# Reciprocals and scaling of attention sums by pairs of groups, and a new order of TensorE work in the last two groups

**Profile.** One profiled execution on the slowest core, in us unless ns is written; L12 is line 12 of the kernel. 1 busy time (PEld: TensorE's weight loads), 2 busy tenths in 40 slices (PEclk: granted clock), 3 DMA queues, 4 the chain that ended last, 5 costly groups with the idle time before them and its releaser, 6 DMA issues.

```text
span 368.7 us, 6695 instructions
## 1 busy us (share of the span) xinstructions
PE 352.3 (96%) x2531; PEld 239.0 (65%) x2531; DVE 274.2 (74%) x374; ACT 250.3 (68%) x328; POOL 201.6 (55%) x282
## 2 busy tenths in 40 slices
PE   7999997899999999999998999999999999999895
PEld 7889786899999999999972333344443443444233
DVE  3996673535538786867558999999999999999424
ACT  1656673756758474665736878787878978788790
POOL 3105746083563327262234557896788959868530
PEclk9999999999999999999999999999999999999999
DMA  7469969976976457653116214082441617110011
GB/s 241 149 267 330 347 232 308 390 268 201 255 249 191 151 178 224 205 172 110 37 48 171 59 56 120 3 174 60 121 112 47 142 45 175 58 46 18 1 60 58
DMA packets 35820, 56.03 MB, mean 152 GB/s; under 512 B 3982, under 2 KB 22748, under 8 KB 35788
## 3 DMA queue, kind: packets, MB, share of 16 engines
q1 hardware_dynamic: 27328, 34.54, 27.9%
q0 software_dynamic: 7232, 19.87, 19.9%
q10 hardware_dynamic: 1228, 1.19, 1.0%
HBM read 37.37 MB, written 17.83 MB: 150 GB/s over the span
## 4 chain that ended last, share of the span: by engine, by line
PE 83%; DVE 6%; ACT 3%; DMA 3%; issue 2%; POOL 2%; SPq 0%; ACTq 0%; DVEq 0%; POOLq 0%
PE ps L1114 14%; PE ps L1401 14%; PE ps L1116 13%; PE ps L1115 13%; PE ps L1269 10%; PE ps L1383 10%; PE ps L1109 5%; DVE negm L988 2%; PE ps L1104 2%; DMA parts_scratch<-parts 2%; ACT probs L805 2%; PE ps L1418 1%; DMA xd_even<-slots_scratch 1%; POOL acc L598 1%; POOL xn L595 1%
## 5 line engine op out<-in xcount | busy, mean ns | idle before, releaser
L988 DVE TENSOR_REDUCE negm<-ps 128x2 f32<-128x1024 f32 x128 | 150.0, 1212 | 12.0 <-PE ps L1269 10.6
L805 ACT ACTIVATE probs<-ps 128x1024 f32<-128x1024 f32 x128 | 127.3, 1024 | 30.9 <-PE ps L1383 29.2
L463 POOL TENSOR_TENSOR wo_l<-raw_wo,wo_h 128x1024 fp32r<-128x1024 f32 x16 | 38.6, 2414 | 68.4 <-ACT wo_h L690 68.3
L1014 DVE TENSOR_TENSOR hidden<-g,hidden 128x640 fp32r<-128x640 f32 x32 | 31.9, 1001 | 47.7 <-ACT hidden L761 47.7
L1401 PE MATMUL ps<-probs,vslot 128*32 128x512 f32 (+1 forms) x584 | 66.7, 528 | 0.3 <-ACT probs L805 0.3
L1269 PE MATMUL ps<-stack 48*128 48x512 f32 x256 | 56.9, 451 | 1.8 <-DVE negm L988 1.3
L1383 PE MATMUL ps<-stack 50*128 50x512 f32 x256 | 58.2, 461 | 0.4 <-ACT probs L805 0.3
L1383 PEld LDWEIGHTS ps<-stack 50*128 50x128 f32 x256 | 23.3, 183 | 42.5 <-DVE negm L988 20.7
L502 POOL DMA_DIRECT2D stack<-parts_scratch x96 | 49.1, 523 | 0.4 <-PE ps L1116 0.4
L1114 PE MATMUL ps<-xdT_h,wi_h 128*128 128x320 f32 x128 | 40.4, 315 | 2.8 <-ACT hidden L761 2.3
L1269 PEld LDWEIGHTS ps<-stack 48*128 48x128 f32 x256 | 23.4, 184 | 27.7 <-ACT probs L805 17.2
(11 more groups left out here) (161 smaller groups left out, 608.1 us busy)
## 6 DMA issues: line engine op xcount, KB each, us to landing
stack<-parts_scratch POOLq DMA_DIRECT2D x96, 128.0 KB, 3.4
raw_wi<-in_L_ffn_wi SPq DMA_DIRECT2D x16, 512.0 KB, 4.8
raw_wo<-in_L_ffn_wo SPq DMA_DIRECT2D x16, 512.0 KB, 4.7
parts_scratch<-parts SPq DMA_DIRECT2D x16, 512.0 KB, 7.1
slots_scratch<-zeros POOLq DMA_DIRECT2D x1, 2560.0 KB, 10.1
acc<-in_L_attn_hidden_states SPq DMA_DIRECT2D x4, 512.0 KB, 5.3
expert_rows_scratch<-y_rows SPq DMA_DIRECT2D x8, 256.0 KB, 2.1
out<-acc SPq DMA_DIRECT2D x3, 512.0 KB, 3.6
```

What stands on the lines that cost most here:

```text
L463: pool.tensor_tensor(piece(k, wi_l, wo_l), piece(k, raw_wi, raw_wo), piece(k, wi_h, wo_h).bitcast(F32), ALU.subtract).then_inc(w_lo[k], 1)
L805: act.activation(probs[:, st, HP * pr:HP * pr + HP, :], ps[:, 2 * slot:2 * slot + 2, :], ACT.Exp, scale=SCALE).then_inc(s_exp, 1)
L988: dve.tensor_reduce(negm[:, g % 2, c:HG * TB:8], ps[:, slot:slot + 2, :], AX_X, ALU.max, negate=True).then_inc(s_red, 1)
L1014: dve.tensor_tensor(hidden[:, tiles, LOW, :], g32[:, j % 2, :, :], hidden[:, tiles, HIGH, :].bitcast(F32), ALU.subtract).then_inc(s_gl, 1)
```

**Timings so far.**

| what | value |
|---|---|
| median of three runs | 371.05 us (370.04 to 371.85) |
| profiled execution: its own time / span of its trace | 370.4 us / 368.7 us |
| busy: PE, PEld | 352.3 us (96%), 239.0 us (65%) |
| busy: DVE, ACT, POOL | 274.2 us (74%), 250.3 us (68%), 201.6 us (55%) |
| granted clock of PE | 0.999 |
| `reduce_max`, 128 of them | 150.0 us busy, 1212 ns each |
| exponentials, 128 of them | 127.3 us busy, 1024 ns each |
| weighing matmuls, 584 | 66.7 us busy |
| chain that ended last, by engine | PE 83%, DVE 6%, ACT 3%, DMA 3%, POOL 2%, issue 2% |
| 240 to 340 us of the span: DVE busy in each 20 us | 19.2 to 19.3 us |

**Computes.**

```python
def block(x):                                # x: 4 x 512 x 256, float32
    xn = layernorm(x)
    qkv = xn @ Wqkv.T + b                    # 16 heads of 16 columns
    scores = einsum('bthd,bshd->bhts', q, k) / sqrt(16)
    ctx = einsum('bhts,bshd->bthd', softmax(scores), v)
    attn = ctx @ out_w.T + out_b
    # top-1 of 8 experts, 320 slots each: gelu(rows @ wi) @ wo, weighted by the gate
    return x + attn + experts(xn)
```

**Modification.** Memory is laid out anew so that the turned rows of both groups of a pair are kept. `turn_out` of an even group only transposes; that of an odd group transposes and then inverts the sums of both groups in one reciprocal. `normalise` scales both groups in one operation, once a pair. The wait of `turn_out` for the scaled context comes once a pair. `turn_context` moves from behind the third reduction (c = 2) to behind the fourth (c = 3). In the last two groups, PE's turn of group 15's maxima moves from ahead of scores 2 and 3 of group 14 to behind them, and the first score of group 15 moves ahead of the weighing of group 14's third block (st = 2). The last even group keeps a reciprocal and a scaling of its own.

```diff
-            def normalise(g):
-                u = g % 2
-                pool.wait_ge(s_rs, g + 1)
-                if u == 0 and g > 1:
-                    pool.wait_ge(s_cT, g // 2)
-                cols = slice(u * HD, (u + 1) * HD)
-                pool.tensor_tensor(ctx_sb[:, :, cols], turned[:, :, cols], rsum[:, u].unsqueeze(2).to_broadcast([P, S // 32, HD]),
-                                   ALU.mult).then_inc(s_ctx, 1)
+            def normalise(q):
+                pool.wait_ge(s_rs, q + 1)
+                if q > 0:
+                    pool.wait_ge(s_cT, q)
+                pool.tensor_tensor(ctx_sb[:].rearrange("p b (u c) -> p u b c", u=2), values_of_pair,
+                                   rsum[:].unsqueeze(3).to_broadcast([P, 2, S // 32, HD]), ALU.mult).then_inc(s_ctx, 1)
...
                 if u == 0 and g > 0:
-                    normalise(g - 1)
+                    normalise(p - 1)
...
-                if u == 1:
-                    normalise(g - 1)
+                if g == GROUPS - 1:
+                    normalise_last()
...
             def turn_out(g):
-                u = g % 2
+                q, u = divmod(g, 2)
                 dve.wait_ge(s_pv, TB * g + TB)
-                if g > 0:
-                    dve.wait_ge(s_ctx, g)
-                dve.transpose(turned[:].rearrange("p b c -> p (b c)"), ps[:, 6, :]).then_inc(s_pt, 1)
-                dve.wait_ge(s_pt, g + 1)
-                sums = turned[:, :, 0] if u else turned[:, :, HD]
-                dve.reciprocal(rsum[:, u], sums).then_inc(s_rs, 1)
+                if q > 0:
+                    dve.wait_ge(s_ctx, q)
+                dve.transpose(turned_rows(u), ps[:, 6, :]).then_inc(s_pt, 1)
+                if u == 1:
+                    dve.wait_ge(s_pt, g + 1)
+                    dve.reciprocal(rsum[:], sums_of_pair).then_inc(s_rs, 1)
...
-                    if g > 1 and g % 2 == 0 and c == 2:
+                    if g > 1 and g % 2 == 0 and c == 3:
                         turn_context(g // 2 - 1)
...
             for g in (MAXED, GROUPS - 1):
-                pe.wait_ge(d_mrow[g % 2], 64 * (g // 2) + 64)
-                scores(g, 0)
+                if g == MAXED:
+                    pe.wait_ge(d_mrow[g % 2], 64 * (g // 2) + 64)
+                    scores(g, 0)
                 scores(g, 1)
                 weigh(g - 1, TB - 1)
-                if g == MAXED:
-                    pe.wait_ge(s_prj, 2 * PAIRS - 5)
-                    pe.wait_ge(s_mev, g + 1)
-                    turn_max(g + 1)
                 for st in range(TB - 1):
                     scores(g, 2 * st + 2)
                     scores(g, 2 * st + 3)
+                    if g == MAXED and st == 0:
+                        pe.wait_ge(s_prj, 2 * PAIRS - 5)
+                        pe.wait_ge(s_mev, g + 1)
+                        turn_max(g + 1)
                     if g == MAXED and st == TB - 2:
                         pe.wait_ge(s_mev, g + 2)
                         project(PAIRS - 3, 1)
+                        pe.wait_ge(d_mrow[(g + 1) % 2], 64 * ((g + 1) // 2) + 64)
+                        scores(g + 1, 0)
                     if g == MAXED:
                         weigh(g, st)
```

More of the change, by code:

```diff
@@ L149, in transformer_block @@
         assert at <= r_weights + 2 * KT * (2 * D + VG) * 4
-        turned, at = place("turned", [P, S // 32, 32], F32, r_weights)
+        TURNED = S + HD
+        turned, at = place("turned", [P, 2 * (TURNED + HD)], F32, r_weights)
         ctx_sb, at = place("ctx_sb", [P, S // 32, 32], F32, at)
-        ctxT, at = place("ctxT", [P, S], F32, at)
-        ctxT_h, at = place("ctxT_h", [P, S], F32R, at)
-        vslot, at = place("vslot", [P, 2, TB, HG, 32], F32, at)
+        assert at <= r_weights + 4 * (3 * D + 4 * CAP)
+        vslot, at = place("vslot", [P, 2, TB, HG, 32], F32, r_weights + 4 * (3 * D + 4 * CAP))
         assert at <= r_weights + 2 * KT * (2 * D + VG) * 4
@@ L163, in transformer_block, with turned_rows, blocks_of @@
         prj, at = place("prj", [P, 2, S], F32, at)
+        ctxT, at = place("ctxT", [P, S], F32, at)
+        ctxT_h, at = place("ctxT_h", [P, S], F32R, at)
+        def turned_rows(u):
+            return turned[:, u * TURNED:u * TURNED + S]
+        def blocks_of(rows):
+            return rows.rearrange("p (b c) -> p b c", c=32)
+        sums_of_pair = turned[:, HD:HD + 2 * S].rearrange("p (u b c) -> p u b c", u=2, c=32)[:, :, :, 0]
+        values_of_pair = turned[:, :].rearrange("p (u x) -> p u x", u=2)[:, :, 0:S].rearrange("p u (b c) -> p u b c", c=32)[:, :, :, 0:HD]
         raw_wi = new("raw_wi", [P, KT, FF], F32)
@@ L544, in copy_v, with normalise_last @@
                 pool.tensor_copy(vslot[:, u, :, :, u * HD:(u + 1) * HD], src[:, u]).then_inc(s_vslot, 1)
-            def normalise(g):
-                u = g % 2
-                pool.wait_ge(s_rs, g + 1)
-                if u == 0 and g > 1:
-                    pool.wait_ge(s_cT, g // 2)
-                cols = slice(u * HD, (u + 1) * HD)
-                pool.tensor_tensor(ctx_sb[:, :, cols], turned[:, :, cols], rsum[:, u].unsqueeze(2).to_broadcast([P, S // 32, HD]),
-                                   ALU.mult).then_inc(s_ctx, 1)
+            def normalise(q):
[4 more added lines that the diff above has]
+                                   rsum[:].unsqueeze(3).to_broadcast([P, 2, S // 32, HD]), ALU.mult).then_inc(s_ctx, 1)
+            def normalise_last():
+                pool.wait_ge(s_rs, PAIRS)
+                pool.wait_ge(s_cT, PAIRS - 1)
+                pool.tensor_tensor(ctx_sb[:, :, 0:HD], blocks_of(turned_rows(0))[:, :, 0:HD],
+                                   rsum[:, 0].unsqueeze(2).to_broadcast([P, S // 32, HD]), ALU.mult).then_inc(s_ctx, 1)
             def context_low(q):
@@ L1030, in turn_out @@
             def turn_out(g):
-                u = g % 2
+                q, u = divmod(g, 2)
                 dve.wait_ge(s_pv, TB * g + TB)
-                if g > 0:
-                    dve.wait_ge(s_ctx, g)
-                dve.transpose(turned[:].rearrange("p b c -> p (b c)"), ps[:, 6, :]).then_inc(s_pt, 1)
-                dve.wait_ge(s_pt, g + 1)
-                sums = turned[:, :, 0] if u else turned[:, :, HD]
-                dve.reciprocal(rsum[:, u], sums).then_inc(s_rs, 1)
+                if q > 0:
[4 more added lines that the diff above has]
+                    dve.reciprocal(rsum[:], sums_of_pair).then_inc(s_rs, 1)
             def turn_context(q):
-                dve.wait_ge(s_ctx, 2 * q + 2)
+                dve.wait_ge(s_ctx, q + 1)
                 if q > 0:
@@ L1074, in _ @@
             turn_out(MAXED)
-            dve.wait_ge(s_ctx, GROUPS - 1)
+            dve.wait_ge(s_pt, GROUPS - 1)
+            dve.reciprocal(rsum[:, 0], sums_of_pair[:, 0]).then_inc(s_rs, 1)
+            dve.wait_ge(s_ctx, PAIRS)
             dve.wait_ge(s_cTh, PAIRS - 1)
@@ L1081, in _ @@
                 dve.wait_ge(s_pv, TB * GROUPS + min(n, 1))
-                dve.transpose(turned[:, blocks].rearrange("p b c -> p (b c)"), ps[:, 7 if n else 6, col]).then_inc(s_last_pt, 1)
+                rows = turned_rows(1)[:, col]
+                dve.transpose(rows, ps[:, 7 if n else 6, col]).then_inc(s_last_pt, 1)
                 dve.wait_ge(s_last_pt, n + 1)
-                dve.reciprocal(rsum[:, 1, blocks], turned[:, blocks, 0]).then_inc(s_last_rs, 1)
+                dve.reciprocal(rsum[:, 1, blocks], blocks_of(rows)[:, :, 0]).then_inc(s_last_rs, 1)
                 dve.wait_ge(s_last_rs, n + 1)
-                dve.tensor_tensor(ctx_sb[:, blocks, HD:], turned[:, blocks, HD:],
+                dve.tensor_tensor(ctx_sb[:, blocks, HD:], blocks_of(rows)[:, :, HD:],
                                   rsum[:, 1, blocks].unsqueeze(2).to_broadcast([P, (end - first) * TB, HD]), ALU.mult
```

**After the run.** Slower: a run takes 0.56% more time than it did.

| | before | after |
|---|---|---|
| median of nine runs | 371.22 us (369.78 to 372.12) | 373.19 us (371.28 to 374.07) |
| profiled execution: its own time / span | 370.4 / 368.7 us | 371.7 / 370.0 us |
| loop: first to last transpose of `turn_out` ahead of the last two groups | 139.04 us (205.48 to 344.52) | 141.81 us (204.91 to 346.72) |
| from that last transpose to the end of the span | 24.18 us | 23.28 us |
| one pair in the loop, mean of five | 21.65 us | 22.12 us |

After to before is 1.0056 (95% interval 1.0035 to 1.0077): about 2.1 us slower (1.3 to 2.9). Five of the nine runs after, with a mean granted clock of 0.993 to 0.995, took 373.19 to 374.07 us, and the other four, at 0.998 to 1.00, took 371.28 to 372.52 us.

A forecast was written before the change was run, and what follows sets the result against it. DVE was taken to set the pace in the loop (busy 19.2 us of every 20), ACT's exponentials the end in the last groups. 371.05 + 1.6 (loop) - 1.1 (last groups) gave about 371.5 us, range 368.6 to 373.1.

The forecast's parts named there:

- The step that failed: Loop, even iteration: some 0.4 us lost a pair, at most 2.4 us; other slack takes part, leaving 1.6 us lost.
- The upper bound of 2.4 us: Loop, even iteration: fourth reduction gains 0.21 us, fifth pays 0.62 us; some 0.4 us lost a pair, six times.
- The saved reciprocal: Loop, odd iteration: 0.26 us a pair off DVE, mostly lost because the fourth reduction waits for PE anyway.
- The last two groups: Groups 14 and 15: ACT's waits of 1.25 and 0.59 us shrink, at most 1.84 us; 1.1 us counted as gained.
- Both reservations: Last groups: group 15's row of maxima must land by DMA; weighing between its first two scores may open small gaps.
- A reason: Loop, odd iteration: fourth reduction waits 0.33 us for PE, whose weighing starts only when the transpose is done.

**Why the prediction was wrong: the mechanism was right, the loss was mis-sized.**

Forecast were 371.5 us and no change to speak of, from 1.6 us lost in the loop and 1.1 us gained in the last groups; measured were 373.19 us, ratio 1.0056 (1.0035 to 1.0077), 0.09 us past the range's end of 373.1 us. That distance is less than the spread of the nine runs (371.28 to 374.07 us), but the interval of the ratio leaves out 1: the kernel did become slower.

**The main cause of the slowdown is where the pair's context is turned.** It is turned once a pair, in the even iteration (the pass of the loop for an even group). Before, the turn stood behind the third reduction, in a pause in which DVE waits for PE's next matmuls anyway, and used it up. Now it stands behind the fourth: the pause is empty (0.29 us) and the turn costs 0.62 us in a stretch where DVE's reductions follow one another without a gap. The fifth reduction starts 4.23 us after the transpose instead of 3.77 us, a pair of groups takes 22.12 us instead of 21.65 us, and six pairs lose 2.8 us. With this move alone, in the kernel before, the pair took 22.13 us and the kernel ran 0.71% slower (0.43 to 1.00). With the turn two places later it was 22.11 us (one run): the price is the lost pause, paid once.

**The step that failed:** "Other slack should take part of it; I count 1.6 us." The forecast named the loss, some 0.4 us a pair and at most 2.4 us, and then discounted it by a third. None of it was taken up. Between the fifth reduction of an even iteration and the first of the next iteration, DVE runs without a gap, before as after. The next wait for PE, in front of the second reduction, did not shrink: 0.19 us before, 0.23 us after. It is no reserve: PE's matmuls for that reduction began 9.71 us after the transpose instead of 9.22 us, later by as much as DVE itself (0.49 us). On the way PE stood 0.31 us for a slot that DVE's reductions free, a wait that the kernel before does not have there.

The upper bound of 2.4 us was a little low as well. The forecast let the fourth reduction start 2.40 us after the transpose, as in the odd iteration; in the even one it starts after 2.47 us, against 2.61 us before. The move so gains 0.14 us and pays 0.62 us: 0.48 us a pair, 2.9 us for six pairs, where 2.77 us were measured and 1.6 us forecast.

**The saved reciprocal** was forecast as mostly lost, and all of it was. In the odd iteration it left the pause longer (0.47 instead of 0.33 us) and the fourth reduction no earlier (2.39 against 2.40 us after the transpose). The changed kernel's pair (22.12 us) is as long as that of the kernel with the move alone (22.13 us), where no reciprocal was saved.

**The longer scaling** on POOL was left out of the sum. It takes 1.06 us for a pair instead of 0.62 us for a group. With the change's pairing kept and the turn put back behind the third reduction, the turn has to wait for it: a pair takes 21.92 us, still 0.27 us more than before. So the new place is the worse one by 0.20 us a pair, but going back to the old one does not undo the pairing's own cost. The losses do not add up, because both draw on the same pause: 0.48 us a pair with the move alone, 0.27 us with the pairing alone, 0.47 us with both.

**The last two groups** were forecast at 1.1 us gained and gave 0.9 us in the profiles (24.18 to 23.28 us from the last transpose of the loop's groups to the end). Both reservations held: group 15's row of maxima lets its first score start only 3.8 us after ACT has written it, and with weighing between the scores ACT has gaps of 0.31, 0.46 and 0.20 us. With only this part of the change in the kernel before, ACT's waits fell from 1.84 to 0.99 us, while the ratio, 0.9984 (0.9959 to 1.0008), cannot be told from none.

**A reason was wrong in one detail.** The prediction explained DVE's pause by PE's weighing, which starts only when the transpose is done. The program has that wait, but it did not set the time: in the odd iteration of the kernel before, the transpose ended at 271.08 us and the weighing began at 271.24 us, at the end of the scores ahead of it. In the changed kernel's even iteration PE runs from the turned maxima to the fourth maxima without a gap (281.75 to 283.86 us). The pause is mostly PE's own work in that place. With the fourth maxima put ahead of the weighing it vanished in the even iteration and fell from 0.47 to 0.16 us in the odd one, but PE then waited 0.64 us for a slot that ACT had not freed, and the kernel took 379.38 us.

Sum: 2.77 us lost in the loop and 0.90 us gained behind it, 1.87 us, within the measured interval of 1.3 to 2.9 us.

**What to carry to other kernels.**

On the engine that sets the pace, ask of each operation whether it stands in a pause or in a gapless run: taking work out of a pause gains nothing, and moving work out of a pause into the run costs its full length less the little by which the operation behind the pause now starts earlier (here 0.62 - 0.14 us). Before counting on "other slack", see who ends that wait; if the other engine is late because it waits for this one, the slack moves along and absorbs nothing. Merging two small operations also makes what depends on them ready later, so look where the consumer stands.

**What the runs showed that was not expected.**

The turn of the context did not get dearer when moved further: one place and two places cost the same, 22.13 and 22.11 us a pair; ACT took the turned context 5.71 and 5.74 us after the transpose, no later than before (5.72 us), since it came to it only then in its own order.

In the profiled execution of the kernel with the pairing kept and the turn back in place, TensorE's granted clock fell to its lower level of 1.2 GHz for some three microseconds in the first group (the columns are those of the busy times above, one stretch a microsecond):

```profile
195.00:196.00 1.00, 0.58 (x6) 0.30 (x4) 0.40 (x2) 1.00 (x3) 1.00 (x3) 1.00 1.16 188
196.00:197.00 1.00, 1.00 (x10) 0.20 (x8) 1.00 (x1) 1.00 (x2) 1.00 (x3) 0.52 0.91 148
197.00:198.00 1.00, 1.00 (x10) 0.03 (x2) 0.20 (x1) 0.24 (x1) 1.00 (x3) 0.50 1.05 302
```

TensorE had been busy for 0.58 us of the microsecond ahead of it. That alone does not explain the fall: in the kernel before, the same work left TensorE busy for 0.59 us of the microsecond from 194.5 us, and the granted clock stayed at 1.00. Why it fell in one execution and not in the other, no run shows. A weighing of eight matmuls took 1.93 us there instead of 1.06 us, and the first transpose of the loop came 19.63 us after the start of the first two reductions behind the last expert's multiplication (187.75 us) instead of 18.23 us in the kernel before. That is why five pairs in the middle of the loop are compared above, and not whole spans.
